# Linear attention's state update: four products of 128 key columns with 64 value columns in place of sixteen of one head each

## What was changed

The sixteen products become four. Product c takes the 128 columns of `kr` that belong to heads 4c to 4c+3 as weights and the 64 value columns of the same four heads as the moving operand, with a view of `v` that skips the zeros. Its output is 128 partitions x 64 columns: four 32 x 16 blocks on the diagonal are the update, the twelve others (a head's keys with another head's values) are computed and not read. The four outputs take 256 columns of the bank in place of 64, and the additions read the diagonal blocks from there.

```diff
--- before.py
+++ after.py
@@ -1157,6 +1157,11 @@
         def rows2(dr, i):
             return dr[at(i):at(i) + P, :]
 
+        def four_values(d, c):
+
+            two = d["v"][:, 4 * c:4 * c + 4].rearrange("p (b h) d -> p b (h d)", h=2)
+            return two.rearrange("p b (g d) -> p b g d", d=HD)[:, :, 0:4:3]
+
         def late(s):
 
             return tuple(range(2 * s, 2 * s + 2)) if 0 <= s < 3 else (s + 3,) if 3 <= s < LATE - 3 else ()
@@ -1274,11 +1279,10 @@
                                      d["em"][:, h % 4, h // 4, :], start=False, stop=(h >= HEADS - 8),
                                      skip_group_check=True)
                     o.then_inc(S["O"], 1)
-                    for h in range(HEADS):
-                        r, c = h % 4, h // 4
-                        o = e.matmul(bE[32 * r:32 * r + 32, 2, c * HD:(c + 1) * HD], d["kr"][:, 32 * h:32 * h + 32],
-                                     d["v"][:, h, HD * (h % 2):HD * (h % 2) + HD], start=True, stop=True,
-                                     skip_group_check=True)
+
+                    for c in range(CH):
+                        o = e.matmul(bE[:, 2, c * 4 * HD:(c + 1) * 4 * HD], d["kr"][:, c * P:(c + 1) * P],
+                                     four_values(d, c), start=True, stop=True)
                     o.then_inc(S["U"], 1)
                 for j in late(s):
                     e.wait_ge(S[f"fx{j % 4}"], 16 * (j // 4 + 1))
@@ -1465,7 +1469,7 @@
                     for r in range(4):
                         at_r = slice(32 * r, 32 * r + 32)
                         o = e.tensor_tensor(st[at_r, :, HD * r:HD * r + HD], st[at_r, :, HD * r:HD * r + HD],
-                                            chunks(bE[at_r, 2, 0:CH * HD], CH), ALU.add)
+                                            chunks(bE[at_r, 2, 0:CH * 4 * HD], CH)[:, :, HD * r:HD * r + HD], ALU.add)
                     o.then_inc(S["st"], 1)
                 for i in tile(s, 1, NT):
                     d, L, t = B[i % 2], i % 2, i // 2 + i % 2 * PAIRS
```

## The computation

```python
q = jax.nn.silu(x @ Wq)
k = jax.nn.silu(x @ Wk)
v = x @ Wv
q, k, v = (split(q), split(k), split(v))      # 16 heads of 16
q = _lrpe(q, theta)                           # concat(q cos, q sin): 32 per head
k = _lrpe(k, theta)
mask = jnp.tril(jnp.ones((n, n), dtype=x.dtype))
energy = jnp.einsum('bhnd,bhmd->bhnm', q, k) * mask
out = jnp.einsum('bhnm,bhmd->bhnd', energy, v)
```

## Baseline

| | before |
|---|---|
| median of 3 runs | 1497.46 us (1490.95 to 1500.09) |
| profiled execution: time / span | 1498.37 us / 1496.6 us |
| granted TensorE clock, mean | 0.982 |
| PE busy (share of the span), instructions | 1421.1 us (95%), 13257 |
| PE weight loads busy | 1242.2 us (83%) |
| VectorE / ScalarE / GpSimd busy | 871.5 / 712.3 / 602.6 us |

### Its profile

How to read it: one execution, slowest core, us unless ns; L and a number is a source line. 1 busy time by engine, 2 the same in 40 slices (tenths; PEclk the granted TensorE clock), 3 DMA queues, 4 the chain that set the end, 5 groups by cost and what they waited for, 6 DMA issues and landing times. The chain is left out here.

```text
span 1496.6 us, 36256 instructions
## 1 busy us (share of the span) xinstructions
PE 1421.1 (95%) x13257; PEld 1242.2 (83%) x13257; DVE 871.5 (58%) x1979; ACT 712.3 (48%) x1656; POOL 602.6 (40%) x1133
## 2 busy tenths in 40 slices
PE   7999999897999999999999998999999999999985
PEld 6888888786999999999999997866787777777775
DVE  5888888364333333334333331366888888888762
ACT  4666666222444444454444442344555555555542
POOL 3655655224121122211122110545667766774432
PEclk9999999999999999999999999999999999999988
DMA  6333333243111111111111111621121221111000
GB/s 186 119 107 116 114 107 118 82 145 116 30 36 50 44 43 43 40 48 42 43 44 51 43 39 52 194 65 50 42 61 48 62 62 48 51 58 34 9 15 22
DMA packets 88732, 100.10 MB, mean 67 GB/s; under 512 B 12432, under 2 KB 75664, under 8 KB 88560
## 3 DMA queue, kind: packets, MB, share of 16 engines
q1 hardware_dynamic: 80704, 78.51, 16.9%
q0 software_dynamic: 6480, 17.70, 4.2%
q10 hardware_dynamic: 1376, 1.57, 0.3%
HBM read 63.28 MB, written 34.47 MB: 65 GB/s over the span
## 5 line engine op out<-in xcount | busy, mean ns | idle before, releaser
L909 PEld LDWEIGHTS ex_hb<-ex_xT,lane_w 128*128 128x128 f32 x3124 | 362.7, 193 | 6.4 <-issue 2.8
L909 PE MATMUL ex_hb<-ex_xT,lane_w 128*128 128x128 f32 x3124 | 363.2, 276 | 2.4 <-ACT lane_w L905 2.4
L1012 DVE TENSOR_TENSOR ex_gT<-ex_gT,ex_hb 128x384 f32<-128x384 f32 (+1 forms) x142 | 69.2, 488 | 334.8 <-ACT ex_gT L975 307.0
L883 POOL COPY slot_idx<-source 128x1 int32<-128x1 int32 x69 | 37.4, 542 | 413.4 <-PE ex_xb L936 413.4
L945 PE MATMUL ex_yb<-w,ex_gT 128*128 x852 | 195.7, 379 | 1.6 <-DVE ex_gT L1014 1.6
L973 ACT ACTIVATE ex_gT<-ex_hb 128x384 f32<-128x384 f32 (+1 forms) x142 | 62.0, 437 | 246.6 <-PE ex_hb L909 245.0
L945 PEld LDWEIGHTS ex_yb<-w,ex_gT 128*128 128x128 f32 x852 | 156.3, 190 | 20.1 <-issue 1.8
L905 ACT COPY lane_w<-w 128x1408 f32 x71 | 96.9, 1365 | 8.1 <-issue 2.1
L1660 POOL DMA_INDIRECT la_a<-yg,place x64 | 69.1, 1079 | 49.9 <-POOLq L55 34.6
L1086 POOL TENSOR_SCALAR la_ln_ve<-la_ln_mv 128x1 f32<-128x1 f32 x128 | 32.9, 257 | 139.6 <-DVE la_ln_mv L1079 134.7
L1416 DVE TENSOR_TENSOR la_em<-la_E,consts 128x512 f32<-128x512 f32 x128 | 79.2, 681 | 6.7 <-PE la_E L1371 6.6
(11 more groups left out here) (263 smaller groups left out, 3144.8 us busy)
## 6 DMA issues: line engine op xcount, KB each, us to landing
yg<-ex_yo SPq DMA_DIRECT2D x71, 128.0 KB, 1.7
w<-in_w SPq DMA_DIRECT2D x16, 384.0 KB, 4.8
w<-in_w SPq DMA_DIRECT2D x16, 352.0 KB, 3.0
w<-in_w SPq DMA_DIRECT2D x16, 320.0 KB, 4.1
wa_xa<-in_x SPq DMA_DIRECT2D x32, 128.0 KB, 2.1
x<-wa_xo SPq DMA_DIRECT2D x32, 128.0 KB, 1.7
xn<-wa_xn SPq DMA_DIRECT2D x32, 128.0 KB, 3.5
xn1T<-wa_x1T SPq DMA_DIRECT2D x32, 128.0 KB, 2.2
```

The source lines that it names most:

```text
L883: e.tensor_copy(d["idx"][:], source[:, i:i + 1]).then_inc(S["idx"], 1)
L909: o = e.matmul(out, lane_w[:, i % 2, k, at:at + P], B[i % 2]["xT"][:, k, :], start=(k == 0), stop=(k == KC - 1))
L1012: o = e.tensor_tensor(g, g, chunks(hb[2 * half + 1][:, 0:n], c1 - c0), ALU.mult)
```

## Forecast, written ahead of the run

TensorE was taken to bound the kernel: 0.34 us more per tile, 11 us over 32 tiles, less 1 us absorbed by idle time, gives 1507.5 us. Range 1499 to 1515 us.

## Measured

The edit cost 0.77% of the run time.

| | before | after |
|---|---|---|
| median of 10 runs | 1498.10 us (1490.95 to 1502.57) | 1510.48 us (1503.81 to 1512.79) |
| ratio, 95% interval | | 1.0077 (1.0058 to 1.0097) |
| profiled execution: time / span | 1498.37 / 1496.6 us | 1505.22 / 1503.4 us |
| granted clock, mean of the profiled execution | 0.982 | 0.985 |
| PE busy, instructions | 1421.1 us, 13257 | 1433.7 us, 12489 |

The account below looks back on a forecast made before the run.

Parts of the forecast that it names:

- TensorE bounds the stage, so the update's price is paid: TensorE, busy 98.43 of 100 us from 1200 to 1300 us, pays nearly all the update's cost in each of 32 tiles.
- A product with 128 weight columns takes 0.109 us per record, whatever it moves: Four wide products: the weight load sets the pace, so eight records take 0.87 us per tile; 64 moving columns hide behind it.
- The sixteen run side by side: State update before: products holding 32 array columns each overlap, under 17 ns per record though each alone lasts 183 ns.
- "The update takes 0.53 us" before: State update before, one tile, 1261.62 to 1262.15: against 0.87 us after, 0.34 us more per tile, 11 us over 32 tiles.
- "I take off 1 us" for idle time that absorbs some: TensorE's remaining 1.6% idle time, waits for ScalarE and VectorE, absorbs a little of the rise: 1 us off.
- The sum: Whole kernel: 11 us more over 32 tiles, less 1 us absorbed, gives 1507.5 us.
- VectorE's additions starting later do no harm: VectorE's four additions keep their shape and start 0.34 us later; TensorE needs their result only much later in the step.
- The way to a time that is not slower: Dense loads at half the c_start products' time: 0.44 us per tile, kernel 1494.5 us; faster by over 1% given 2%.

## Looking back

### Why the prediction was right, and where two of its terms were not

The main cause of the measured 1.0077 (1.0058 to 1.0097): the update's sixteen small products cost TensorE 0.293 us per tile by themselves, four wide ones 0.893 us, in a stage where TensorE has next to no idle time. The price of each kind by itself, its own price, is what a second, repeated set of it added to a tile. 0.600 x 31 tiles is 18.6 us; the stage of the state update grew by 11.3 us and the kernel by some 12 us. The other 7.3 us went into waits for VectorE that had been there before.

- **TensorE bounds the stage, so the update's price is paid.** Right. It was busy 98.43 of 100 us in the middle of the stage before and 99.88 us after. With the four products issued twice, the stage grew by another 31.5 us for 27.7 us of products, and the kernel by 28.7 us in the medians and 33 to 35 us at the same granted clock.
- **A product with 128 weight columns takes 0.109 us per record, whatever it moves.** Right: a second set cost 0.112 us per record, and with 16 moving columns in place of 64 the update still took 0.91 us, against 0.94 us, the kernel taking the same time at the same granted clock. The Trainium skill ("TensorE: Matmul & The Clock Gate", section "LDWEIGHTS (loading the stationary operand)") has the load's time as about the number of weight columns over 1.2 in ns, not the rows; by it, 128 columns take an estimated 107 ns. The 109 to 112 ns here are near it.
- **The sixteen run side by side.** Right, and it is over half of the matter: with the same sixteen in the order of their output groups, neighbours in the same group, the own price rose from 0.29 to 0.64 us per tile. The Trainium skill ("TensorEngine Tiling (Array Packing)", section "Key Properties") says that different tiles of the array can load weights and multiply in parallel; the order of the sixteen shows that this trace agrees, for column groups.
- **"The update takes 0.53 us" before.** This term was mis-sized. The distance from the update's first start to the next group's start, in one tile, was read as the products' price. That tile is one of 12 in 31 in which the next group, the recurrence's gates, waits for the cell state `c` from VectorE: it began 0.14 us after VectorE ended `c`, and in 19 tiles with no such wait the distance is 0.445 us. Of that only 0.293 us is the products' own; the rest is the change from products of 32 columns to full ones, which stays after the change, mostly ahead of the update then. So the rise is 0.60 us per tile and not 0.34 us: 18.6 us gross instead of 11.
- **"I take off 1 us" for idle time that absorbs some.** Also mis-sized: 7.3 us were absorbed. The key transposes of the next tile had waited for `y`, the gated output, from VectorE; the distance from the query transposes to them fell from 20.8 to 14.7 us over the stage, 6.1 us. The waits for `c` were worth the other 1.2 us. VectorE was late in both; with the update longer, it is not.
- **The sum.** The two errors have opposite signs and nearly the same size (+7.6 and -6.3 us), so 1507.5 us came out beside the measured 1510.48 us, inside the range. That this is so near is luck in these two terms.
- **VectorE's additions starting later do no harm.** Right for this change: no wait of TensorE for `state` shows in the trace, while VectorE's own idle time ahead of the additions rose from 16.2 to 27.6 us. With the four products issued twice 2.8 us of waits for `y`, which VectorE computes behind the additions, were back.
- **The way to a time that is not slower**, the array taking full products at 0.055 us each: did not come: the full products took 0.112 us each. The 0.055 us would need the load to take half as long, and no run showed that.

### What to carry to other kernels

Do not count products, and do not count a record's own duration: price them by the distance from start to start, and take a product's own price from a long row of the same kind. Fusing products that stood in different column groups into full ones, with blocks computed that nobody reads, trades an overlap for a smaller count: here 32 records at 0.0092 us became 8 at 0.112 us. If small products must be fused, stop while two groups can still take turns (eight products of 64 columns lost 4.7 us in the stage at equal clock, four of 128 lost 11.3), and keep neighbours in the order in different groups. And before a distance between two groups is taken for a price, look at several tiles and at what the next group waits for: here 12 of 31 tiles held a wait, and the view of waits listed one of them.

### What the runs showed of the hardware that was not expected

All three shapes load 1,024 columns of weights per tile in their records. The own price per record (the eight and the sixteen by group are estimates: their distances to the next group's second record, 1.849 and 1.902 us, less the 1.263 us that did not belong to the products before and after the change):

| products per tile | records | us per tile | us per record | ns per column of the 1,024 |
|---|---|---|---|---|
| 4 of 128 columns | 8 | 0.893 | 0.112 | 0.87 |
| 8 of 64, two groups in turn | 16 | 0.59 | 0.037 | 0.57 |
| 16 of 32, group by group | 32 | 0.64 | 0.020 | 0.62 |
| 16 of 32, four groups in turn | 32 | 0.293 | 0.0092 | 0.29 |

Four groups in turn gave 3.0 times the pace of the full array and two groups 1.5 times, not four and two times. Why one group alone, 0.020 us per record, still beats a quarter of a full load (0.028 us) was not tried.

The mean granted clock of an execution went from 0.978 to 0.989 among these kernels, and about 12 us of time went with it in one and the same kernel, as much as the change itself cost. The kernels with more work per tile often had a slightly higher mean than before (0.982): 0.983 after, 0.984 with the sixteen group by group, 0.985 with the sixteen twice. That made small losses look smaller in the medians (3.5 us for a second set of sixteen) than between runs of equal clock (about 7 us) or in the stage (6.5 us, and 8.2 us without the clock's share). What decides the clock of an execution was left open.
